# Normalising the next chunk's rows after the carry copies instead of before them, in a fused two-layer recurrent block

### What is the reference?

```python
xn = layernorm(x)                                  # layer 0
k, v, r = xn @ Wk.T, xn @ Wv.T, sigmoid(xn @ Wr.T)
# scan over time: wkv = state + exp(time_first) * k*v
#                 state = exp(-exp(time_decay)) * state + k*v
s = (r * wkv) @ Wo.T
g = silu((silu(xn @ wg.T) * (xn @ wu.T)) @ wd.T)   # int weights / 127, hidden 3072
x = x + s * g
xn = layernorm(x)                                  # layer 1
# differences of neighbouring rows, each blended with a softmax over 512
# guidance rows, then averaged over the last 8 positions with fixed weights
s = trajectories(xn, guidance)
g = silu(xn @ (ternary(W) * scale).T)
x = x + s * g
```

### What does the change do?

The call of `ln_apply` for the next chunk leaves the end of the chunk, where it stood ahead of the carry copies, and goes to the start of the next chunk, after SyncE's load of x has been put down. On VectorE and TensorE the normalise steps therefore come after the carry copies; the statistics (`rstd0`) are computed where they were.

```diff
@@ start of a chunk
             for j in range(NT):
                 ln_sq_tile(xcur, j, 0)
             rstd0 = ln_finish(0)
-            xn0_ap = ln_apply(xcur, 0, xn0T, rstd0)
+        xn0_ap = ln_apply(xcur, 0, xn0T, rstd0)
         E["tensor"].wait(sem_v, xn0_ap)
@@ end of a chunk
                 ln_sq_tile(xnx, j, 0)
             rstd0 = ln_finish(0)
-        if c + 1 < NCH:
-            xn0_ap = ln_apply(xnext, 0, xn0T, rstd0)
         E["vector"].wait(sem_v, R.val("v"))
         E["vector"].tensor_copy(mwb4[:, 0:1], mwb4[:, idx0 + 3:idx0 + 4],
                                 _inc=(sem_v, 1))
```

### What did one profiled run look like?

How to read it: one execution, slowest core, us unless ns; L and a number is a source line. 1 busy time by engine, 2 the same in 40 slices (tenths; PEclk the granted TensorE clock), 3 DMA queues, 4 the chain that set the end, 5 groups by cost and what they waited for, 6 DMA issues and landing times.

```text
span 3086.5 us, 24282 instructions; the slowest of 8 cores (3078.0 to 3086.5 us)
## 1 busy us (share of the span) xinstructions
PE 1989.8 (64%) x8773; PEld 882.9 (29%) x8773; DVE 987.3 (32%) x1624; ACT 527.0 (17%) x847; POOL 148.7 (5%) x83
## 2 busy tenths in 40 slices
PE   3775214688438974588646884479744886479744
PEld 1332101233113432233223332134322332234311
DVE  1420233331335223252233423343232522343232
ACT  1110222111111111120211112111111112111121
POOL 0000000000000010000100000000100001000100
PEclk9887656899668986799777996689866998689967
DMA  7997210432023410333004320143102430042200
GB/s 176 208 204 180 82 55 21 174 126 82 7 79 132 150 41 14 123 123 150 7 14 164 131 95 7 41 171 141 51 14 96 150 150 7 14 171 109 82 7 28
DMA packets 64501, 291.39 MB, mean 94 GB/s; under 512 B 2945, under 2 KB 3458, under 8 KB 58242
## 3 DMA queue, kind: packets, MB, share of 16 engines
q1 hardware_dynamic: 50322, 252.10, 21.8%
q0 software_dynamic: 14064, 37.75, 6.7%
HBM read 273.07 MB, written 44.04 MB: 103 GB/s over the span
## 4 chain that ended last, share of the span: by engine, by line
PE 56%; DVE 15%; DMA 13%; issue 6%; ACT 5%; POOL 3%; DVEq 0%; SPq 0%; ACTq 0%; POOLq 0%
PE pa L53 25%; PE pb L53 19%; PE pc L53 7%; DVE argA L53 5%; PE pt L53 3%; DVE argC L53 3%; DMA ring<-wk_i 3%; DMA ring<-wd_i 2%; POOL argA L53 2%; DMA ring<-wuT 2%; PE pd L53 2%; DMA wu_i<-ring 2%; ACT argA L53 2%; ACT L53 2%; DVE stats L53 2%
## 5 line engine op out<-in xcount | busy, mean ns | idle before, releaser
L53 PE MATMUL pa<-xn0T,ring 128*128 128x512 bf16 x2304 | 575.0, 395 | 223.1 <-DMA ring<-wk_i 106.1
L53 PE MATMUL pb<-xn0T,ring 128*128 128x512 bf16 x2304 | 554.5, 384 | 0.0
L53 PEld LDWEIGHTS pa<-xn0T,ring 128*128 128x128 bf16 x2304 | 229.8, 100 | 516.4 <-issue 263.1
L53 PEld LDWEIGHTS pb<-xn0T,ring 128*128 128x128 bf16 x2304 | 228.9, 99 | 284.6 <-issue 22.9
L53 PE MATMUL pt<-identb,xnt 128*128 128x128 bf16 x512 | 64.7, 305 | 313.2 <-DVE xnt L53 313.2
L53 PE MATMUL pa<-ring,argA 128*128 128x512 bf16 x768 | 187.1, 408 | 109.8 <-DMA ring<-wd_i 72.0
L53 ACT ACTIVATE argC<-pa 128x512 bf16<-128x512 f32 (+1 forms) x112 | 73.7, 658 | 906.2 <-PE pa L53 884.9
L53 PE MATMUL pa<-guidb,argA 128*128 128x512 bf16 x256 | 107.4, 595 | 117.4 <-DVE argA L53 117.4
L53 DVE TENSOR_TENSOR argA<-argC,argB 128x512 bf16<-128x512 bf16 x192 | 81.6, 425 | 262.9 <-ACT argC L53 262.9
L53 ACT ACT_TABLE_LOAD x66 | 84.7, 1283 | 409.8 <-PE pc L53 201.6
L53 DVE CAST argB<-pa 128x512 bf16<-128x512 f32 (+1 forms) x112 | 85.9, 767 | 182.1 <-PE pa L53 182.1
(11 more groups left out here) (133 smaller groups left out, 1716.6 us busy)
## 6 DMA issues: line engine op xcount, KB each, us to landing
ring<-wu_i SPq DMA_DIRECT2D x14, 3072.0 KB, 11.1
ring<-wg_i SPq DMA_DIRECT2D x14, 3072.0 KB, 10.8
ring<-wd_i SPq DMA_DIRECT2D x14, 3072.0 KB, 10.2
out<-argA SPq DMA_DIRECT2D x32, 512.0 KB, 2.6
ring<-wk_i SPq DMA_DIRECT2D x7, 2048.0 KB, 13.6
ring<-wv_i SPq DMA_DIRECT2D x7, 2048.0 KB, 18.0
ring<-wr_i SPq DMA_DIRECT2D x7, 2048.0 KB, 7.8
ring<-wo_i SPq DMA_DIRECT2D x7, 2048.0 KB, 7.7
```

The costliest lines, as they stand in the source:

```text
L53: ins = getattr(eng, attr)(*args, **kwargs)
```

### What were the times without the change?

| | us |
|---|---|
| time, median of 3 runs | 3097.91 (3091.3 to 3156.57) |
| the profiled execution, its time | 3088.26 |
| the profiled execution, span of the slowest core | 3086.5 |
| TensorE matmuls busy | 1989.8 (64%) |
| VectorE busy | 987.3 (32%) |
| ScalarE busy | 527.0 (17%) |
| granted TensorE clock, mean of that core | 0.806 of full speed |

### Faster or slower?

New time over old: 0.9804, so faster.

The changed kernel takes 0.9804 of the time of before, 95% interval 0.9789 to 0.9819: the median goes from 3094.7 to 3033.9 us, 60.8 us less. (In some executions the cores of one die, or of both, ran at a lower granted clock; those clearly longer for it are left out of the ratios and times, and the traces of the two experiments with wk ahead of x are compared on cores 4 to 7, which kept their clock in both.) The forecast was 3036 us and 59 us less. The interval holds 0.98, so whether the change passes the 2% border stays open.

The account below looks back on a forecast made before the run. TensorE was taken to starve at chunk seams, where the queue's wait for the carry holds the loads. Five seams give 50 us, the first about 11, the last costs about 1.6: about 59 of some 3094, so 3036 us, range 3022 to 3054.

Parts of the forecast that it names:

- the 2% border: Whole kernel: time predicted just about there; faster by over 2% given 0.45, within 2% 0.53, slower 0.02.
- The five inner seams: Between chunks, excluding first and last seams: the queue's wait for the carry goes, saving 10.0 us each, 50 us together.
- The first seam: First chunk boundary: the chunk's statistics stay in front, and the shifted normalise steps are worth about 11 us.
- The last seam pays the copies: Before the last chunk: no x is loaded, so no wait on the carry; the copies cost about 1.6 us.
- The sum: Over all seams together: about 59 us saved of some 3094 us.
- The steps would hide: At a seam: normalise steps, delayed 1.8 us, end near 911.5 and hide under the wk load, some 5 us to spare.
- The clock would give nothing back: TensorE at K's start: idle before K either way, so its clock starts as low as before; no gain.
- The strongest way to the other side: At seven seams: wk lands no earlier, beside store and steps; copies cost 1.6 us each, 3105 us; slower 0.02.

### Why was the prediction right?

The main cause: at the seam between two chunks of the kernel before, the load of wk stood in SyncE's queue behind a wait for the carry copies, and the copies stood on VectorE behind the normalise steps, none of which the load needs. The change moves the copies ahead of the steps, so wk is issued 3.29 us after the last store in place of 13.26, and is in flight while the steps run. With the changed order kept and the loads alone held until the steps are done, the kernel took 0.9998 of the time before; with the old order kept and the loads of wk and wv moved ahead of that wait, and of the load of x, 0.972. The gain is the queue's, not VectorE's. The time, 0.9804 of before, came out on the 2% border where the forecast had put it, with the interval on both sides of it.

**The five inner seams, 10.0 us each.** There are seven seams; the first and the last have terms of their own below. The forecast took the 10.0 us from the queue's wait for the carry, 68.3 us over six seams less the 18.3 of the first, and let the load take its 15.2 us as before. Right, and slightly too large: over the eight cores wk is issued 9.98 us earlier in the mean, but K follows its issue after 13.85 us in place of 13.44, so that it starts 9.6 us earlier a seam, 47.9 us in the five. (The 15.2 us were one seam on the slowest core.) The Trainium skill, "DMA: Bandwidth & Descriptors", section "Rules for kernel authors", says to issue a DMA early, compute, and wait late, so that its fixed setup cost overlaps. The runs here agree, and more than the setup overlaps: 9.4 us of the normalise steps lie inside the 15.2 us of one load. They add that the place of an unrelated wait in the issuing queue decides what "early" is.

**The first seam, put at about 11 us.** Right in its mechanism, too small in size. There the statistics of the next rows are made inside the seam, and ScalarE loads a table (1.28 us) before it finishes them. Timeline of that seam, before and after:

```profile
533.77 0.61 DVE L53 SCALAR_TENSOR_TENSOR stats<-stats 128x1 f32<-128x1 f32 x4
534.45 1.28 ACT L53 ACT_TABLE_LOAD   x1 [4.70 <-DVE stats L53]
...
536.46 0.81 DVE L53 TENSOR_SCALAR xnt<-xb,stats 128x1024 bf16<-128x1024 f32 x1 [2.08 <-ACT stats L53]
...
550.31 0.65 SPq L53 DMA_DIRECT2D ring<-wk_i  x1
```

```profile
543.63 0.61 DVE L53 SCALAR_TENSOR_TENSOR stats<-stats 128x1 f32<-128x1 f32 x4
544.32 1.28 ACT L53 ACT_TABLE_LOAD   x1 [4.71 <-DVE stats L53]
545.20 0.69 DVE L53 COPY x1prev<-xa 128x1024 f32<-128x1024 f32 x1
...
546.32 0.81 DVE L53 TENSOR_SCALAR xnt<-xb,stats 128x1024 bf16<-128x1024 f32 x1 [0.44 <-ACT stats L53]
546.52 0.39 SPq L53 DMA_DIRECT2D ring<-wk_i  x1
```

VectorE waited 2.08 us for ScalarE before; now the carry copies fill that gap and 0.44 us is left, so the copies are nearly free here. From the start of the last statistics steps of VectorE to the issue of wk it was 16.54 us and is 2.89 us: 13.65 us, not 11. The forecast had counted the shifted steps, 11.2 us, and not that the copies, 1.65 us, drop out of the way as well; that is most of the difference. Over the eight cores K starts 13.3 us earlier in this seam.

**The last seam pays the copies, 1.6 us.** Right. No x is loaded there, so wk was never held by the carry, and K waits for the normalised rows alone (the issue of wk and the first K matmul, before and after):

```profile
2710.19 0.38 SPq L53 DMA_DIRECT2D ring<-wk_i  x1
...
2721.18 3.57 PE L53 MATMUL pa<-xn0T,ring 128*128 128x512 bf16 x8 [1.15 <-DVE mwb L53]
```

```profile
2658.56 0.38 SPq L53 DMA_DIRECT2D ring<-wk_i  x1
...
2671.20 3.57 PE L53 MATMUL pa<-xn0T,ring 128*128 128x512 bf16 x8 [1.16 <-DVE xn0T L53]
```

10.99 us has become 12.64 us: 1.65 us lost, on the one seam that shows what the change does where it frees no load.

**The sum, 59 us.** Counted from the last store to the first K matmul, the eight cores gain 47.9 us in the inner seams and 13.3 us in the first, and lose 1.65 us in the last: 59.5 us, and the mean span is 59.2 us shorter. The mechanism was right, but that the sum fits so closely is in part luck: the inner seams were put about 2 us too high and the first seam about 2 us too low.

**The steps would hide with some 5 us to spare.** Right: TensorE still waits 31.0 us for wk over six seams, 5.2 us each, between the last transposes and K. With the old order kept and wk and wv put ahead of the wait for the carry and of the load of x, which takes this wait away too, the kernel took 3002.2 us, some 32 us less than the changed one. There wk is issued 2.9 us earlier still in an inner seam (0.43 us after the last store), and K, now released by the normalised rows, follows its issue after 11.2 us in place of 13.85: with x behind it in the queue wk landed 8.5 us after its issue in one seam, against 14.9 us with x ahead of it in the kernel before.

**The clock would give nothing back.** Right: from the first K matmul to the issue of wr, which the last one releases, it takes 16.1 us a seam in both kernels (mean of cores and seams). Stretches of the seam before and after (from:to, length, PE busy, PEld, DVE, ACT, POOL, granted clock, DMA share, GB/s):

```profile
912.00:927.00 15.00, 0.00 (x0) 0.00 (x0) 0.00 (x0) 0.00 (x0) 0.00 (x0) 0.50 0.89 331
927.10:930.00 2.90, 2.89 (x7) 1.02 (x8) 0.00 (x0) 0.00 (x0) 0.00 (x0) 0.50 0.96 412
...
933.00:940.00 7.00, 7.00 (x34) 3.18 (x33) 0.00 (x0) 2.35 (x5) 0.00 (x0) 1.00 0.01 2
```

```profile
908.00:913.30 5.30, 0.00 (x0) 0.00 (x0) 0.00 (x0) 0.00 (x0) 0.00 (x0) 0.50 1.00 427
913.30:916.30 3.00, 2.95 (x8) 1.03 (x9) 0.00 (x0) 0.00 (x0) 0.00 (x0) 0.50 0.99 426
...
919.30:926.00 6.70, 6.70 (x32) 3.04 (x31) 0.00 (x0) 2.21 (x4) 0.00 (x0) 1.00 0.00 0
```

After 15 us of idling and after 5 us of it, K starts at a granted clock of 0.50, the 1.2 GHz level, and 6 us later it is at 1.00 (2.4 GHz). The first eight K matmuls take 3.57 us in both.

**The strongest way to the other side**, a load that lands no earlier because it shares the time with the store and the steps, did not come: the load took 0.4 us longer in the mean of the inner seams, against the 10 us by which it was issued earlier.

### What carries over to other kernels?

A wait in the queue that issues the loads held back every load that stood behind it in program order, also those that did not need it. When an engine idles for a load, look at when that load was issued and what the queue itself was waiting for; then either let the awaited work be done earlier, as here (2%), or put the load ahead of that wait (2.8% here, where it also went ahead of another load of 2 MB). Moving work ahead of other work on the same engine cost its own length where no load was freed by it and no gap took it up: 1.65 us in the last seam here.

### What did the runs show of the hardware that was not expected?

The wait for wk is not alike on the cores. In the profiled run of before it is 104.5 to 108.9 us on cores 1, 3, 5 and 6 and 94.0 to 96.6 us on cores 0, 2, 4 and 7, one of each pair of neighbours; and the cores with the longer wait for wk have the shorter one for wd (71.5 to 72.1 against 81.5 to 83.3 us), so that the two together differ by little. After the change it is again one of each pair (35.6 to 40.1 us on cores 0, 3, 4 and 6, 22.5 to 25.0 on the others), with wd the other way round. That the neighbours contend for a shared memory is a guess that no run here tests. The Trainium skill, "HBM Reference", section "Specifications (TRN2)", states that the two cores of a pair share the bandwidth of one memory, about 358 GB/s each when both stream, and that a core streaming alone measures about 425 GB/s. The 427 GB/s of one core over 5.3 us of the seam above is near the second figure; the trace of each core counts from its own first instruction, so no run here shows what its neighbour did in those microseconds.

TensorE reached the higher clock sooner after some starts than after others, with the same work. From the first K matmul to the start of the third group of eight it took between 4.50 and 6.40 us, over all cores and seams of the two kernels whose queue issues wk ahead of x. In the shortest case the granted clock was 0.50 in the first 2.1 us and 0.89 in the next 2 us; in a longest one it was 0.50 in both, with TensorE busy throughout in either. That is up to about 2 us a seam of scatter, as large as the 1.65 us that the copies cost.
